# Value and band products of four heads in one block in a two-layer attention kernel

### What is the reference?

```python
def _L0_attn_ref(x, W_q, W_k, W_v, W_o, b_o, rel_k, rel_v):     # h = 16 heads, d = 8, CLIP = 16
    ...
    rel_idx = jnp.clip(r[None, :] - r[:, None], -CLIP, CLIP) + CLIP
    a_k = rel_k[rel_idx]
    a_v = rel_v[rel_idx]
    scores = jnp.einsum('bhid,bhjd->bhij', q, k) + jnp.einsum('bhid,ijd->bhij', q, a_k)
    scores = jnp.where(causal[None, None], -jnp.inf, scores)
    attn = jax.nn.softmax(scores / jnp.sqrt(jnp.float32(d)), axis=-1)
    ctx = jnp.einsum('bhij,bhjd->bhid', attn, v) + jnp.einsum('bhij,ijd->bhid', attn, a_v)
    ctx = ctx.transpose(0, 2, 1, 3).reshape(b, n, h * d)
    return ctx @ W_o + b_o
```

### Which lines change?

The step list of layer 0 gets one value step for four heads (a "quad", two pairs), and the value step makes the band products too. `probT` and `pwin` get three buffers of a pair each instead of two; `cT` loses its own memory and is laid over `q1`. The waits count quads. The strings of order are new for all four engines, those of GpSimd, ScalarE and VectorE also in the tail.

```diff
+QUADS = PAIRS // 2
+HELD = 3
 TENSOR_ORDER = """
-    a2 b5 a7 b1 a5 b2 a4 b2 ...
+    a2 b5 a8 b1 a7 b1 a1 b1 ...
...
 SCALAR_TAIL = """
-    b13 a8 b9 a8 b9 a8 b9 a8 b8 a32"""
+    b13 a8 b6 a8 b6 a8 b6 a8 b6 a8 b7 a8 b4 a16"""
...
-        cT = sb("cT", [P, HALF, N])
-        pwin = sb("pwin", [P, 2, 2, WIN])
-        probT = sb("probT", [P, 2, 2, TT, P])
+        pwin = sb("pwin", [P, HELD, 2, WIN])
+        probT = sb("probT", [P, HELD, 2, TT, P])
...
-        a1 = q1
+        a1, cT = q1, q1[:, 0:HALF, :]
...
-        for p in range(PAIRS):
-            MAIN += [("score", 2 * p + 2), ("turn", 2 * p), ("band", p), ("score", 2 * p + 3), ("turn", 2 * p + 1), ("value", p)]
-        MAIN += [("value", PAIRS)]
-        MAIN += [("band", PAIRS), ("band", PAIRS + 1)]
+        for k in range(QUADS):
+            MAIN += [("score", 4 * k + 2), ("turn", 4 * k), ("score", 4 * k + 3), ("turn", 4 * k + 1), ("value", k)]
+            MAIN += [("score", 4 * k + 4), ("turn", 4 * k + 2), ("score", 4 * k + 5), ("turn", 4 * k + 3)]
+        MAIN += [("value", QUADS)]
...
+        def quads_before(b, p):
+            return units(b, QUADS, (p - HELD) // 2 + 1)
...
-            def values(b, p):
+            def values(b, k):
...
                 for j in range(t + 1):
-                    for par in range(2):
-                        s = STRIP * (2 * q + par)
-                        ins = pe.matmul(psa[s:s + STRIP, XB, P * t:P * t + P], vp[:, j, h + par, :], probT[:, p % 2, par, j, :],
+                    for c in range(HG):
+                        p, s = 2 * k + c // 2, STRIP * c
+                        ins = pe.matmul(psa[s:s + STRIP, XB, P * t:P * t + P], vp[:, j, HG * g + c, :], probT[:, p % HELD, c % 2, j, :],
                                         start=(j == 0), stop=False)
...
-            def bands(b, p):
+            def bands(b, k):
...
-                for par in range(2):
-                    s = STRIP * (2 * q + par)
-                    ins = pe.matmul(psa[s:s + STRIP, XB, P * t:P * t + P], pick, pwin[:, p % 2, par, 0:P],
+                for c in range(HG):
+                    p, s = 2 * k + c // 2, STRIP * c
+                    ins = pe.matmul(psa[s:s + STRIP, XB, P * t:P * t + P], pick, pwin[:, p % HELD, c % 2, 0:P],
                                     start=False, stop=(t == 0))
...
-                if kind == "band":
-                    if i >= 2:
-                        bands(b, i - 2)
                 if kind == "value" and i:
                     values(b, i - 1)
+                    bands(b, i - 1)
...
-                    if i >= 4:
-                        act.wait_ge(val_mm, units(b, PAIRS, i // 2 - 1))
-                        act.wait_ge(pwin_ready, units(b, PAIRS, i // 2 - 1))
+                    if i // 2 >= HELD:
+                        act.wait_ge(val_mm, quads_before(b, i // 2))
+                        act.wait_ge(pwin_ready, units(b, PAIRS, i // 2 - HELD + 1))
```

More of the change, by code:

```diff
@@ L70 @@
 TENSOR_ORDER = """
[L71 to L74, removed]
+    a2 b5 a8 b1 a7 b1 a1 b1 a2 b1 a1 b1 a1 b1 a3 b2 a2 b1 a1 b1 a1 b1 a1 b1 a4 b3 a3 b3 a4 b3 a5 b3 a9 b1 a1 b1 a1
+    b1 a5 b2 a2 b4 a4 b3 a5 b3 a1 b2 a1 b1 a1 b1 a1 b2 a2 b3 a3 b2 a1 b1 a1 b2 a2 b4 a3 b2 a2 b1 a3 b6 a2 b1 a1 b2
+    a1 b3 a2 b3 a1 b2 a1 b1 a2 b3 a2 b3 a3 b2 a2 b3 a2 b1 a5 b3 a2 b1 a2 b2 a6 b2 a2 b1 a1 b2 a2 b2 a2 b1 a2 b3 a2
+    b3 a2 b1 a3 b3 a2 b1 a3 b6 a2 b5 a6"""
 TENSOR_LAST = """
@@ L79 @@
 SCALAR_ORDER = """
[L80 to L83, removed]
+    b3 a2 b2 a12 b2 a5 b1 a12 b9 a2 b3 a4 b1 a1 b1 a4 b2 a5 b2 a3 b1 a1 b1 a4 b1 a1 b1 a4 b4 a5 b2 a4 b4 a3 b2 a1 b2
+    a1 b3 a3 b1 a1 b3 a1 b2 a2 b1 a2 b4 a3 b1 a1 b1 a3 b3 a1 b3 a3 b2 a1 b4 a1 b5 a3 b1 a1 b2 a1 b3 a3 b1 a1 b4 a4
+    b1 a1 b3 a2 b1 a2 b1 a4 b1 a1 b1 a3 b2 a4 b2 a1 b1 a1 b1 a3 b3 a1 b3 a4 b4 a5 b4 a6 b10 a9"""
 SCALAR_LAST = """
@@ L86 @@
 SCALAR_TAIL = """
-    b13 a8 b9 a8 b9 a8 b9 a8 b8 a32"""
+    b13 a8 b6 a8 b6 a8 b6 a8 b6 a8 b7 a8 b4 a16"""
 POOL_ORDER = """
-    b1 a2 b3 a195 b119 a6 b10 a7"""
+    b1 a2 b3 a145 b119 a6 b10 a7"""
 POOL_LAST = """
@@ L92 @@
 POOL_TAIL = """
-    a4 b7 a8 b9 a8 b9 a8 b9 a8 b14 a26"""
+    a4 b7 a8 b6 a8 b6 a8 b6 a8 b6 a8 b9 a8 b8 a10"""
 VECTOR_ORDER = """
[L95 to L98, removed]
+    b2 a2 b2 a4 b1 a6 b1 a8 b3 a1 b2 a3 b2 a2 b1 a2 b2 a2 b1 a3 b4 a8 b3 a1 b1 a4 b1 a1 b1 a4 b2 a5 b1 a1 b1 a3 b2
+    a2 b2 a2 b2 a4 b2 a3 b3 a2 b3 a1 b2 a1 b1 a2 b1 a1 b5 a4 b2 a1 b1 a1 b2 a2 b2 a3 b2 a3 b3 a1 b6 a2 b1 a1 b2 a2
+    b3 a2 b3 a2 b3 a2 b1 a1 b2 a4 b4 a2 b2 a3 b3 a4 b1 a4 b2 a5 b3 a1 b1 a1 b2 a3 b3 a2 b2 a4 b5 a8 b9 a4 b3 a1 b1
+    a1 b1 a1 b1 a1 b2 a7"""
 VECTOR_LAST = """
@@ L101 @@
 VECTOR_TAIL = """
-    b1 a1 b3 a1 b1 a2 b2 a2 b3 a1 b3 a4 b2 a1 b1 a2 b3 a1 b3 a4 b2 a1 b1 a2 b3 a1 b3 a4 b2 a1 b1 a2 b3 a1 b3 a4 b2
-    a1 b1 a2 b4 a1 b1 a24"""
+    b1 a1 b3 a1 b1 a2 b2 a2 b5 a1 b1 a4 b2 a3 b4 a5 b2 a3 b4 a5 b2 a3 b4 a5 b2 a3 b4 a5 b2 a1 b1 a2 b5 a5 b2 a1 b1
+    a11"""
 FIRST = [("ident", P), ("wk", C), ("wq", C), ("wv", C), ("bo", C), ("rel", R + 1), ("head", HG)]
@@ L224, in build @@
         turned_flat = probT[:].rearrange("p a h j i -> p (a h j i)")
-        cT_flat, bandT_flat = cT[:].rearrange("p a n -> p (a n)"), bandT[:].rearrange("p a n -> p (a n)")
+        cT_flat, bandT_flat = q1[:, 0:HALF, :].rearrange("p a n -> p (a n)"), bandT[:].rearrange("p a n -> p (a n)")
         corr_flat = corr[:].rearrange("p a h w r -> p (a h w r)")
@@ L380, in closed_group @@
         def closed_group(i):
-            p = i - 1
-            return p // (2 * TT) - 1 if p % (2 * TT) == 0 and p else None
+            return i // TT - 1 if i % TT == 0 and i else None
+        def quads_before(b, p):
+            return units(b, QUADS, (p - HELD) // 2 + 1)
         def lead1(b):
@@ L521, in window @@
                 pool.wait_ge(pT_ev_v, units(b, PAIRS, p + 1))
-                if p >= 2:
-                    pool.wait_ge(band_mm, units(b, PAIRS, p - 1))
-                ins = pool.tensor_tensor(pwin[:, p % 2, :, 0:P], probT[:, p % 2, :, t, :],
+                if p >= HELD:
+                    pool.wait_ge(band_mm, quads_before(b, p))
+                ins = pool.tensor_tensor(pwin[:, p % HELD, :, 0:P], probT[:, p % HELD, :, t, :],
                                          nearT[:, 0:P].unsqueeze(1).broadcast_to([P, 2, P]), ALU.mult)
                 if t:
-                    ins = pool.tensor_tensor(pwin[:, p % 2, :, P:WIN], probT[:, p % 2, :, t - 1, 0:R],
+                    ins = pool.tensor_tensor(pwin[:, p % HELD, :, P:WIN], probT[:, p % HELD, :, t - 1, 0:R],
                                              nearT[:, P:WIN].unsqueeze(1).broadcast_to([P, 2, R]), ALU.mult)
@@ L533, in copy_v @@
                 if b:
-                    pool.wait_ge(val_mm, units(b - 1, PAIRS, PAIRS // 2 * (k + 1)))
+                    pool.wait_ge(val_mm, units(b - 1, QUADS, QUADS // 2 * (k + 1)))
                 pool.tensor_copy(vp[:, :, HH * k:HH * (k + 1), 0:D0],
@@ L551, in step_a @@
                     copy_v(0, 1)
-                if kind == "value" and i == PAIRS // 2 + 4 and b + 1 < NB:
+                if kind == "value" and i == QUADS // 2 + 2 and b + 1 < NB:
                     copy_v(b + 1, 0)
-                if kind == "band" and i == PAIRS + 1 and b + 1 < NB:
+                if kind == "value" and i == QUADS and b + 1 < NB:
                     copy_v(b + 1, 1)
@@ L658, in turn_prob @@
                 ins.then_inc(pT_mm, 1)
-            def values(b, p):
[L661 to L666, removed]
+            def values(b, k):
+                g, t = k // TT, k % TT
+                pe.wait_ge(pT_ev_a, units(b, PAIRS, 2 * k + 2))
+                pe.wait_ge(pT_ev_v, units(b, PAIRS, 2 * k + 2))
+                if k % (QUADS // 2) == 0:
+                    pe.wait_ge(v_copied, units(b, 2, 2 * k // QUADS + 1))
+                if k == 0 and b:
@@ L667, in values @@
                     pe.wait_ge(x1T_ev, b)
-                elif p and p % (2 * TT) == 0:
+                elif k and t == 0:
                     pe.wait_ge(ctx_ev, units(b, G0, g))
                 for j in range(t + 1):
-                    for par in range(2):
-                        s = STRIP * (2 * q + par)
-                        ins = pe.matmul(psa[s:s + STRIP, XB, P * t:P * t + P], vp[:, j, h + par, :], probT[:, p % 2, par, j, :],
+                    for c in range(HG):
+                        p, s = 2 * k + c // 2, STRIP * c
+                        ins = pe.matmul(psa[s:s + STRIP, XB, P * t:P * t + P], vp[:, j, HG * g + c, :], probT[:, p % HELD, c % 2, j, :],
@@ L674, in values @@
                                         start=(j == 0), stop=False)
                 ins.then_inc(val_mm, 1)
-            def bands(b, p):
-                g, t, q, h, n, w0 = pair(p)
-                pe.wait_ge(pwin_ready, units(b, PAIRS, p + 1))
-                for par in range(2):
-                    s = STRIP * (2 * q + par)
```

(29 more changed lines are left out.)

### What did one profiled run look like?

One profiled execution on the slowest core, in us unless ns is written; L12 is line 12 of the kernel. 1 busy time (PEld: TensorE's weight loads), 2 busy tenths in 40 slices (PEclk: granted clock), 3 DMA queues, 4 the chain that ended last, 5 costly groups with the idle time before them and its releaser, 6 DMA issues.

```text
span 1941.2 us, 39262 instructions
## 1 busy us (share of the span) xinstructions
PE 1579.9 (81%) x13356; PEld 1111.5 (57%) x13356; DVE 1138.5 (59%) x3165; ACT 873.5 (45%) x2103; POOL 866.9 (45%) x1291
## 2 busy tenths in 40 slices
PE   5986998699859995999499949994999485999450
PEld 3554676367636673667366736673667364777240
DVE  4666666676557656675666566656665643333543
ACT  2442663266326632574157415651574072565220
POOL 4763553545345435453445443544454202343655
PEclk7896999699969996999699968996999697999775
DMA  4920000000000000000000000000000000121211
GB/s 172 409 92 22 1 18 18 33 1 18 18 33 2 18 18 33 1 18 18 33 1 18 18 28 1 18 18 11 1 2 2 19 8 11 52 60 48 72 52 48
DMA packets 59922, 71.18 MB, mean 37 GB/s; under 512 B 9168, under 2 KB 50128, under 8 KB 59600
## 3 DMA queue, kind: packets, MB, share of 16 engines
q1 hardware_dynamic: 51408, 58.18, 8.7%
q0 software_dynamic: 4096, 8.40, 1.4%
q10 hardware_dynamic: 4224, 2.10, 0.4%
HBM read 31.15 MB, written 37.49 MB: 35 GB/s over the span
## 4 chain that ended last, share of the span: by engine, by line
PE 70%; DVE 13%; POOL 7%; issue 5%; ACT 3%; DMA 1%; SPq 0%; POOLq 0%; DVEq 0%; ACTq 0%
PE psa L657 9%; PE psb L747 8%; PE psa L673 7%; PE psb L769 7%; PE psa L644 6%; PE psb L760 5%; PE psa L895 4%; PE psa L682 4%; PE psb L832 3%; PE psb L850 3%; POOL sent L592 3%; PE psa L916 2%; POOL vp L618 2%; DVE x L1109 2%; DVE bandT L1157 1%
## 5 line engine op out<-in xcount | busy, mean ns | idle before, releaser
L524 POOL TENSOR_TENSOR pwin<-probT,second_sb 128x256 f32<-128x256 f32 x256 | 163.7, 639 | 549.4 <-DVE probT L1154 465.8
L933 ACT ACTIVATE prob<-psa,negmax 128x384 f32<-128x384 f32 (+3 forms) x512 | 268.0, 527 | 110.7 <-DVE negmax L1124 105.2
L1120 DVE TENSOR_TENSOR psa<-psa,corr 128x144 f32<-128x144 f32 (+1 forms) x512 | 158.6, 310 | 230.4 <-PE psa L644 224.7
L1124 DVE TENSOR_REDUCE negmax<-psa 128x1 f32<-128x384 f32 (+3 forms) x512 | 251.4, 491 | 17.5
L657 PE MATMUL psa<-first_sb,prob 128*128 128x128 f32 x1280 | 244.2, 290 | 10.7 <-DVE probT L1154 4.7
L953 ACT ACTIVATE probT<-psa 128x128 f32<-128x128 f32 (+3 forms) x256 | 111.7, 436 | 251.0 <-PE psa L657 250.5
L508 POOL TENSOR_TENSOR corr<-cN,second_sb 128x288 f32<-128x288 f32 (+1 forms) x256 | 198.0, 775 | 15.6 <-DVE psa L1120 8.1
L657 PEld LDWEIGHTS psa<-first_sb,prob 128*128 128x128 f32 x1280 | 148.0, 144 | 93.7 <-issue 74.1
L516 POOL TENSOR_TENSOR corr<-corr,second_sb 128x256 f32<-128x256 f32 x256 | 186.4, 729 | 18.8
L673 PE MATMUL psa<-probT,vp 128*32 128x128 f32 x2560 | 193.2, 281 | 0.9 <-ACT ctx_all L940 0.9
L747 PE MATMUL psb<-k,q 128*128 128x128 f32 (+3 forms) x512 | 191.5, 457 | 1.2 <-DVE q L1291 0.9
(11 more groups left out here) (211 smaller groups left out, 2685.0 us busy)
## 6 DMA issues: line engine op xcount, KB each, us to landing
sent<-x SPq DMA_DIRECT2D x37, 512.0 KB, 12.8
qk_parts<-p SPq DMA_DIRECT2D x16, 384.0 KB, 2.9
qs<-qk_parts SPq DMA_DIRECT2D x192, 32.0 KB
ks<-qk_parts SPq DMA_DIRECT2D x192, 32.0 KB
ks<-sent SPq DMA_DIRECT2D x78, 64.0 KB, 1.7
sent<-ks SPq DMA_DIRECT2D x78, 64.0 KB, 1.6
we_sb<-in_we SPq DMA_DIRECT2D x1, 4352.0 KB, 16.2
x_sb<-in_x SPq DMA_DIRECT2D x8, 256.0 KB, 2.7
```

Source lines behind the costliest of these rows:

```text
L524: ins = pool.tensor_tensor(pwin[:, p % 2, :, 0:P], probT[:, p % 2, :, t, :], nearT[:, 0:P].unsqueeze(1).broadcast_to([P, 2, P]), ALU.mult)
L933: act.activation(prob[:, u // 2 % 2, u % 2, 0:n], scores_at(u)[:, 0:n], ACT.Exp, bias=negmax[:, u // 2, u % 2:u % 2 + 1]).then_inc(exp_don ...
L1120: dve.tensor_tensor(scores_at(u)[:, n - nw:n], scores_at(u)[:, n - nw:n], corr[:, u // 2 % 2, u % 2, w0:WG, :].rearrange("p w r -> p (w r) ...
L1124: dve.tensor_reduce(negmax[:, u // 2, u % 2:u % 2 + 1], scores_at(u)[:, 0:n], AX.X, ALU.max, negate=True).then_inc(max_ready, 1)
```

### How fast was the old version?

| what | value |
|---|---|
| median of 3 runs | 1938.74 us (1937.57 to 1946.01) |
| the profiled execution: its time, its span | 1943.02 us, 1941.2 us |
| TensorE matmul busy | 1579.9 us (81%) |
| TensorE weight load busy | 1111.5 us (57%) |
| VectorE busy | 1138.5 us (59%) |
| ScalarE busy | 873.5 us (45%) |
| GpSimd busy | 866.9 us (45%) |
| the chain that ended last | PE 70%, DVE 13%, POOL 7%, issue 5%, ACT 3% |

### Faster or slower?

Change in run time: -7.4%.

The changed kernel takes 1797.04 us (median of 4 runs, 1796.49 to 1798.22) against 1941.33 us of the kernel before (median of 4 runs, 1937.57 to 1946.01): a ratio of 0.9256 with a 95% interval of 0.9232 to 0.9281, 144 us less.

A forecast was written before the change was run, and what follows sets the result against it. The prediction took TensorE to bound the interleaved attention: 43 us from value blocks plus 24 us from band blocks make 67 us, of which about two thirds, 45 us, is kept, giving 1894 us, between 1858 and 1932.

The forecast's parts named there:

- TensorE as the limit: Where both layers' attention runs interleaved, TensorE bounds the kernel: waits from 640 to 700 us are almost all its own instructions.
- A block of four heads takes about as long as one of two: In TensorE's value and band products, four strips run side by side, so four heads take about the time of two.
- The number of blocks: 64 blocks of four heads, so 64 x 0.67 = 43 us for values and 64 x 0.38 = 24 us for bands.
- What a block saves: On TensorE, each block of four heads saves one pair's value block, 0.67 us, and one band block, 0.38 us.
- 0.12 us for a return: Fixed cost of a pair's value block on TensorE, about 0.12 us, besides 0.055 us for each instruction.
- Two thirds of the saving come home: Of 67 us saved on TensorE, about 45 us is kept, as waits for exponentials and evictions grow.
- two turns of four losing the block behind them: TensorE's waits grow above all in the two turns of four without a value block behind them; no separate size.
- The new order taken as without effect: The stretches between batches and the tail, with their new order, were taken as unchanged.
- The way to the slower side: Transposes lack filling work, each of 64 blocks waits 1.5 us more: 96 us lost, about 1968 us; chance of slower 0.09.

### Why was the prediction wrong?

The 144 us come from two parts of the change, and both were measured apart. The new blocks, four heads with all four strips side by side, in the old orders took 1851.9 us, 86 us less than the 1937.7 us before; the new orders on the old blocks took 1885.7 us, 53 us less than 1938.6. The prediction had the right mechanism for the blocks, but counted half of them, and it put the orders at nothing.

**TensorE as the limit: held.** The new blocks in the old orders took 130 us off TensorE's busy time (1579.9 to 1449.8 us) and 86 us off the kernel's; no other engine's busy time fell by as much as 10 us. The third buffer of `probT` and `pwin` comes with the blocks; its share was not measured.

**A block of four heads takes about as long as one of two: held.** The largest pair took 1.39 us for values and bands, the largest block of four now takes 1.27; the smallest took 0.68 and takes 0.58. With the value products of a block issued head after head, so that neighbours share a strip, the kernel took 1865.4 us, 68 us more than with the four strips in turn.

**The number of blocks: this step failed.** The prediction said that there are 64 blocks of four heads. There are 128: each batch has 16 heads with 4 row tiles each, so 64 units of one head and one row tile (the description of the kernel says 128, which is wrong), four units make a block, and there are 8 batches. The count stood on the page of the kernel before, where GpSimd's mask product for the bands has x256, once for each pair of heads, and a block is two pairs:

```profile
L524 POOL TENSOR_TENSOR pwin<-probT,second_sb 128x256 f32<-128x256 f32 x256 | 163.7, 639 | 549.4 <-DVE probT L1154 465.8
```

With 128 the prediction's own terms, 0.67 us for a value block and 0.38 us for a band block, give 134 us instead of 67.

**What a block saves: one return too few.** The prediction let each block of four save one value block and one band block, and with each of them one return from strip products to full-width ones. But values and bands now follow one another, so a block returns once where two pairs returned four times: three returns fewer, not two. With the bands moved behind the next score product the kernel took 1816.3 us, 19 us more than the changed kernel, 0.15 us for each of the 128 returns. With the prediction's own 0.12 us for a return, 134 + 128 x 0.12 gives 149, and the timeline gives 147.

**Two thirds of the saving come home: near, but partly by luck.** The blocks alone brought 86 of 147 us, 59%. The rest is found in two places. The transposes wait for the eviction of the one ahead, 41.5 us instead of 6.0, as foreseen for turns with no block behind them; with the new orders on the old blocks they wait 10.1 us, and with the new blocks in the old orders 35.5 us, so the blocks bring this wait. (The prediction had two turns of four losing the block behind them; in the new step list it is three, since before a band or a value step stood behind each turn.) The other place was not foreseen: the first batch, where no layer 1 work stands between layer 0's steps. Its saving was to be 147 / 8 = 18 us, and its attention ended 15 us later instead, 158.7 us from the start against 143.2. With the new blocks in the old orders it ended at 161.8 us, so 37 us are missing there, while the seven batches behind it took 1254.8 us instead of 1366.2: 111 of the 128 us came home. More of the missing part was lost in the first batch than in the waits that were foreseen. The window from 80 us to the end of the first batch's attention, in the kernel with the new orders alone and in the changed kernel (length, busy us of TensorE, its weight loads, VectorE, ScalarE and GpSimd, granted clock, DMA share, GB/s):

```profile
80.00:143.50 63.50, 56.30 (x666) 36.72 (x666) 44.98 (x99) 31.14 (x62) 44.16 (x77) 1.00 0.51 192
```

```profile
80.00:158.70 78.70, 67.04 (x669) 40.80 (x668) 44.10 (x95) 29.22 (x60) 41.97 (x73) 0.59 0.40 149
```

About the same number of instructions ran at a granted clock of 0.59, most of the time at the lower level of 1.2 GHz, instead of 1.00. TensorE is busy 10.7 us longer there and idle 4.5 us longer: the transposes of one turn of the last row tile take 1.09 us instead of 0.63 (around 86 us), and a largest block takes 2.38 us (from 96.07 us) instead of 1.27 in a later batch. Every kernel here with the new blocks ended the first batch's attention late, at 158.7 to 168.0 us, so it goes with the blocks. That the clock alone made the loss was not tried.

**The new order taken as without effect: this step failed.** The prediction said that the stretches between batches and the tail would be unchanged. The new orders alone cut TensorE's idle time in the seven batches behind the first from 181 to 137 us: its waits for ScalarE's `qkT` fall from 65.8 to 33.8 us, for VectorE's `x` from 35.3 to 18.9, for ScalarE's `prob` ahead of the scores from 24.7 to 9.4 and for VectorE's `crel` from 18.1 to 5.5, while its waits for `picked` grow from 4.7 to 36.7. Which part of the strings does it was not tried.

**The way to the slower side**, 1.5 us more wait for each block, did not come: 35 us of new waits are 0.28 us for each of 128 blocks.

With 128 blocks, two thirds of 134 us and 53 us for the orders, the same argument gives 1941 - 89 - 53 = 1799 us. This is hindsight: the 53 us are a measured term, and the 89 us lie near the 86 measured because a saving taken too small (134, not 147) meets a share taken too large.

### What carries over to other kernels?

Multiply a saving by a count read from the profile's "x" column, not by one worked out from the loops. When a change comes with a new order of the work, price the order apart: put the old order under the new work and the new order under the old work, and see whether the two add up. Here products that fill only a strip of the array belonged together in one block with all strips in it, since the block of four lasted about as long as the block of two and the return to full-width products was paid once. A saving on the busiest engine can also be given back where that engine has nothing else to do, as in the first batch here.

### What did the runs show of the hardware?

Products for different strips of the array start out of the order of issue: with all values of a block ahead of its bands, head after head, bands of the other heads started 0.3 us ahead of the last value product. With the four strips split into two pairs, the smallest block took 0.58 us, as with four strips in turn, and the largest 1.74 instead of 1.27; the kernel lost 24 us, where 98 had been worked out, as an estimate, for products that start strictly in the order of issue.

A return from strip products to full-width ones costs about 0.15 us (19 us for 128 more of them). The Trainium skill, "TensorEngine Tiling (Array Packing)", Key Properties, says that tiles operate independently; this agrees with the early starts above. The Trainium skill says in the same place that "Changing tiling mode (not just tile) drains the TensorE"; the 0.15 us of a return agrees with that in direction.

In the first batch, from 80 us to the end of its attention, the granted clock was 0.59 on average in the changed kernel, most of the time the level of 1.2 GHz, and 1.00, the level of 2.4 GHz, with the new orders on the old blocks; about the same number of instructions took 78.7 us instead of 63.5. TensorE's transposes waited 6.9 us for evictions there, against 2.0. In the changed kernel the clock was 1.00 from 66 to 68 us, TensorE waited 0.62 and 0.72 us ahead of two turns (those at 66.45 and 67.95 us), and from 70 to 72 us the clock was 0.50; with the new orders alone the waits in that place were 0.19 and 0.23 us, and the clock stayed at 1.00. The Trainium skill, "TensorE: Matmul & The Clock Gate", Part 1, says that the throttled state is the default and activity releases it; the trace agrees in direction, with 0.59 in the kernel whose TensorE waits more and 1.00 in the other.
